# An adaptive-norm block with attention and eight experts: one load issued by ScalarE, the first transposes ahead of the biases, the last down products tile by tile

## The chip, the cores and the metric

The kernel runs on the 8 cores of one Trainium2 chip. Each core takes 256 of the 2,048 tokens and does all of the block for them; nothing passes between cores. The time is that of the slowest core, in device microseconds. Core engines are named TensorE (PE), VectorE (DVE), ScalarE (ACT), GpSimd (POOL) and SyncE (SP); an engine carries out its instructions in the order in which they are written, and waits on semaphores.

## The reference

With c of 128 elements per batch row, six vectors come from one product, and the block is two modulated parts, an attention over groups of 4 tokens and a mixture of 8 experts:

```python
mod = (_silu(L0_c) @ L0_wmod).reshape(L0_c.shape[0], 6, 1, -1)
sa, ca, ga, sb, cb, gb = (mod[:, 0], mod[:, 1], mod[:, 2], mod[:, 3], mod[:, 4], mod[:, 5])
ga = (2 * (ga >= 0) - 1) * jnp.maximum(jnp.abs(ga), 0.25)
gb = (2 * (gb >= 0) - 1) * jnp.maximum(jnp.abs(gb), 0.25)
h = _layernorm(x, axis=-1) * (1 + ca) + sa
x = x + ga * _L0_attn_ref(h, ...)
h = _layernorm(x, axis=-1) * (1 + cb) + sb
x = x + gb * _L0_ffn_ref(h, ...)
```

The attention multiplies h twice, by `proj_qk_w` (with a bias) and then by `in_proj_w` (with a bias), for q and k, and likewise for v. The expert part computes `silu(h @ gate) * (h @ up)` and then `@ down` for each of the 8 experts (width 512), all in float32, and sums them with router weights.

## The kernel before

Everything on a core is 128 partitions high. Its 256 tokens are two tiles of 128 (`TILES = 2`), x with a few columns of biases is one load of 128x264.

**Loads.** SyncE issues all loads, in the order x, `attn_qk_sb` (the q-k weights), `mod_a_sb` (shift and scale weights of the first part, 128x256, L270). It then waits for the last two (L271, L272) and issues `attn_v_sb`, `late_sb` and the eight expert loads of 768 KB (L273 to L276).

**Front part.** TensorE starts with eight idle matmuls (`warm`, L441: products of zeros that nobody reads). It then forms the joint weights: `qk_w` times the two halves of `in_wT_qk` (L541), which gives one matrix each for q and k in PSUM (`joint_ps`). The next two matmuls (L546) are the first shift and scale from `mod_a_sb` and `c_silu`. Behind them stand one idle matmul (`WARM["mod"]`, L548), two matmuls for the biases of q and k (L550), the two transposes of the normalised x (`xn`, L556), two more idle matmuls (`WARM["h"]`), and the q and k matmuls (L562, L563). VectorE computes the layernorm and `xn` (L786), adds the modulation into `mods` (L789), copies the joint weights from PSUM to `a_qkv` (L791) and makes the second tile of `hT` (L794); ScalarE, which has done nothing since `c_exp` (L376), makes the first tile of `hT` (L380). The q matmul waits for both tiles of `hT` and for `a_qkv`. Scores, softmax, the weighing of v, the output projection, the second norm and h2 follow in a chain from engine to engine.

**Expert part.** TensorE goes through 16 pairs of 2x128 columns (`PAIRS`), two pairs an expert: gate and up products of pair p, then the down product of pair p - 3 (`LAG`). From expert 3 on, the products are split into three (`three`, L463 to L465) with weights that ScalarE rounds to `w_hi` (L359) and GpSimd subtracts to `w_lo` (L253). ScalarE does the rounding between its silus, by a table that says after which pair how many parts are to be rounded (`HI_AT`): two of them, of expert 3, directly after the silu of pair 0. Each waits for its expert's load, and everything behind it on ScalarE waits with it.

**Last expert.** Its token weights are already in its up products, so its down products (`down_last`, L443 to L454) go straight into two sums, `last_ps[0]` and `last_ps[1]`, one a tile. Pair 14 does tile 0 and then tile 1, pair 15 the same, each two matmuls. VectorE adds each tile to the rest when it is complete (`take_last`, L769). SyncE stores tile 0 (L278), ScalarE tile 1 (L435).

A float32 matmul is two passes of its columns in the trace: a count of x4 is two matmuls. The idle matmuls and biases are 128 columns wide.

Of the kernel before, what the change touches and what calls it, by code (L numbers as in the profile page):

```python
# [26 lines left out]
ACT = mybir.ActivationFunctionType  # L27
# [27 lines left out]
LAG = 3  # L55
# [6 lines left out]
WARM = {"start": 8, "mod": 1, "h": 2, "k": 1, "x1": 1, "x2": 3, "h2": 2}  # L62
# [9 lines left out]
def adaln_block(nc, xs, mod_a, attn_qk, attn_v, late, experts, out_t):  # L72
# [19 lines left out]
    with ExitStack() as ctx:  # L92
# [174 lines left out]
        def _(sp):  # L267
            sp.dma_start(x[:, :], xs).then_inc(x_in, 16)
            sp.dma_start(attn_qk_sb[:, :], attn_qk).then_inc(attn_qk_in, 16)
            sp.dma_start(mod_a_sb[:, :], mod_a).then_inc(mod_a_in, 16)  # L270
# [80 lines left out]
        def _(act):  # L351
# [21 lines left out]

            act.preload_act_table(ACT.Exp)
            act.wait_ge(x_in, 16)
            act.activation(c_exp[:, :], col(C_COL), ACT.Exp, scale=-1.0).then_inc(c_exp_done, 1)  # L376

            act.wait_ge(mod_a_ready, 1)
# [59 lines left out]
        def _(pe):  # L438
# [4 lines left out]
            def down_last(p):  # L443

                first = 2 * (p % PAIRS_E)
                if p == IN_PARTS:
                    pe.wait_ge(cwB_ready, E // 2)
                pe.wait_ge(act_done, p + 1)
                for t in range(TILES):
                    for c in range(2):  # L450
                        last = pe.matmul(last_ps[t], w_raw[:, E - 1, 2, tile(first + c)], act_f[:, p % RING, c * N + t * P:c * N + (t + 1) * P],  # L451
                                         start=p == IN_PARTS and c == 0, stop=p == PAIRS - 1 and c == 1)
                    if p == PAIRS - 1:
                        last.then_inc(last_up, 1)  # L454
# [93 lines left out]
            warm(WARM["mod"], m_ps[1])  # L548
            for i in range(2):
                last = pe.matmul(wide(bias_ps, i), in_wT_qk[:, tile(i)], col(QK_B).to_broadcast([P, P]), start=True, stop=True)  # L550
            last.then_inc(bias_up, 1)

            pe.wait_ge(ident_set, 1)
            for t in range(TILES):
                pe.wait_ge(xn_ready, t + 1)
                pe.transpose(xT_ps[t][:, 0:P], xn[:, t, :], ident[:, :]).then_inc(xT_up, 1)  # L556
            warm(WARM["h"], m_ps[1])

# [66 lines left out]
            for p in range(PAIRS + LAG):  # L625
# [14 lines left out]
                if 0 <= p - LAG < SPLIT_PAIR:  # L640
                    down(p - LAG)
                elif SPLIT_PAIR <= p - LAG < IN_PARTS:
                    down_split(p - LAG)
                elif p >= LAG:
                    down_last(p - LAG)
                if p == PE_AT["cwT"]:
# [3 lines left out]
                    last.then_inc(cwT_up, 1)  # L650

        @block.vector
        def _(dve):
# [136 lines left out]
            dve.wait_ge(a_qk_up, 1)  # L790
            dve.tensor_copy(a_qkv[:, 0:2 * D], joint_ps[:, 0:2 * D]).then_inc(a_qk_ready, 1)  # L791
# [104 lines left out]
```

## Time and profile before

| what | us |
|---|---|
| median of 3 runs | 64.67 (64.34 to 64.78) |
| the profiled execution's own time | 64.89 |
| span of its slowest core (core 2) | 63.2 |
| spans of the 8 cores | 62.3 to 63.2 |
| TensorE busy on core 2 | 58.6 (93%) |
| VectorE, ScalarE, GpSimd busy | 33.4, 31.3, 32.3 |

The page describes one execution on its slowest core; the timeline and the chain can be asked for each core. A start is in microseconds from the span's start. The time around the span is 64.89 - 63.2 = 1.69 us. Busy TensorE says little here, as idle matmuls count as busy.

### The profile page before, as it was taken

To read this page: it belongs to the slowest core of one execution; us is meant where nothing else is said; L and a number is where in the kernel's file an instruction comes from. 1 tells how busy PE (TensorE), PEld (TensorE's weight loads), DVE (VectorE), ACT (ScalarE), POOL (GpSimd) and SP (SyncE) were. 2 spreads that over 40 slices of the span, in tenths; PEclk is the share of its full clock that TensorE was granted. 3 is DMA by queue.
4 is the path that set the end of the run, shared out by engine and by line. 5 is a ranking of instruction groups with operands and counts; after the bars stand their busy time and mean duration, and the time that the engine had idled before them with its cause. 6 is when DMAs were issued, how large, how long until landed. Compare 5 with 4: busy or idle time off the path is not lost.

```text
span 63.2 us, 1129 instructions; the slowest of 8 cores (62.3 to 63.2 us)
## 1 busy us (share of the span) xinstructions
PE 58.6 (93%) x384; PEld 52.9 (84%) x384; DVE 33.4 (53%) x95; ACT 31.3 (50%) x62; POOL 32.3 (51%) x52
## 2 busy tenths in 40 slices
PE   2999999989988999899999999999999999999940
PEld 3998889978977987588878988989999999999930
DVE  1153518481734680598344337754575786884540
ACT  5400343372422309999699485655467646703000
POOL 4955805600082000000999999999589993403000
PEclk9999999999999999999999999999999999999999
DMA  0741938999999999995100000000000000000002
GB/s 0 213 77 17 284 54 196 346 280 327 323 276 300 314 300 319 319 370 226 48 0 0 10 0 5 0 0 0 0 5 0 0 0 0 10 0 0 0 0 83
DMA packets 2166, 7.43 MB, mean 118 GB/s; under 512 B 240, under 2 KB 1008, under 8 KB 2160
## 3 DMA queue, kind: packets, MB, share of 16 engines
q1 hardware_dynamic: 2016, 7.29, 38.3%
q10 hardware_dynamic: 144, 0.07, 0.4%
q8 instruction: 3, 0.05, 0.3%
q14 instruction: 3, 0.02, 0.1%
HBM read 7.22 MB, written 0.13 MB: 116 GB/s over the span
## 4 chain that ended last, share of the span: by engine, by line
PE 54%; DMA 31%; SPq 5%; ACT 3%; DVE 2%; issue 2%; DVEq 0%
DMA w_raw<-experts 26%; PE e L458 9%; DMA mod_a_sb<-mod_a 6%; PE u L458 5%; PE u L465 4%; PE g L465 4%; PE g L464 4%; PE u L464 4%; PE u L463 4%; PE g L463 4%; PE e L465 3%; PE e L464 3%; PE e L463 3%; PE m L451 3%; PE g L458 3%; PE m L638 3%
## 5 line engine op out<-in xcount | busy, mean ns | idle before, releaser
L253 POOL TENSOR_TENSOR w_lo<-w_raw,w_hi 128x512 fp32r<-128x512 f32 x14 | 17.6, 1284 | 10.5 <-ACT w_hi L359 10.5
L372 ACT ACTIVATE silu_g<-g 128x512 f32<-128x512 f32 x16 | 9.5, 592 | 5.2 <-PE g L465 3.6
L359 ACT ACTIVATE w_hi<-w_raw 128x512 fp32r<-128x512 f32 x14 | 8.1, 620 | 2.6 <-DMA w_raw<-experts 2.5
L747 DVE TENSOR_TENSOR act_f<-silu_g,u 128x512 f32<-128x512 f32 x8 | 5.5, 687 | 6.3 <-ACT silu_g L372 3.3
L752 DVE TENSOR_TENSOR act_lo<-u,act_hi 128x512 fp32r<-128x512 f32 x8 | 5.5, 692 | 4.8 <-ACT act_hi L366 4.8
L441 PE MATMUL m<-idle 128*128 128x128 f32 x32 | 6.4, 353 | 1.1 <-DVE idle L772 1.1
L747 DVE TENSOR_TENSOR u<-silu_g,u 128x512 f32<-128x512 f32 x8 | 5.6, 697 | 2.8 <-PE u L465 2.4
L366 ACT ACTIVATE act_hi<-u 128x512 fp32r<-128x512 f32 x8 | 4.8, 596 | 3.9 <-DVE u L747 3.9
L458 PE MATMUL g<-h,w_raw 128*128 128x256 f32 x24 | 6.4, 388 | 0.2 <-ACT h L411 0.2
L441 PEld LDWEIGHTS m<-idle 128*128 128x128 f32 x32 | 5.7, 261 | 1.1 <-DVE idle L772 1.1
L262 POOL TENSOR_TENSOR acc<-acc,part 128x256 f32<-128x256 f32 x6 | 4.4, 736 | 4.2 <-DVE part L761 4.2
L458 PE MATMUL e<-act_f,w_raw 128*128 128x256 f32 x24 | 6.6, 396 | 0.0
L458 PE MATMUL u<-h,w_raw 128*128 128x256 f32 x24 | 6.3, 387 | 0.1
L463 PE MATMUL g<-h_hi,w_lo 128*128 128x256 f32 x20 | 6.3, 317 | 0.0
L465 PE MATMUL g<-h_lo,w_hi 128*128 128x256 f32 x20 | 5.6, 280 | 0.0
L464 PE MATMUL g<-h_hi,w_hi 128*128 128x256 f32 x20 | 5.6, 280 | 0.0
L458 PEld LDWEIGHTS g<-h,w_raw 128*128 128x128 f32 x24 | 4.3, 190 | 1.3 <-ACT silu_g L372 0.5
L458 PEld LDWEIGHTS u<-h,w_raw 128*128 128x128 f32 x24 | 4.4, 190 | 1.0 <-DVE act_f L747 0.5
L458 PEld LDWEIGHTS e<-act_f,w_raw 128*128 128x128 f32 x24 | 4.2, 189 | 1.0
L465 PE MATMUL e<-act_lo,w_hi 128*128 128x256 f32 x16 | 4.5, 280 | 0.0
L465 PE MATMUL u<-h_lo,w_hi 128*128 128x256 f32 x16 | 4.5, 280 | 0.0
L464 PE MATMUL u<-h_hi,w_hi 128*128 128x256 f32 x16 | 4.5, 279 | 0.0
(164 smaller groups left out, 124.4 us busy)
## 6 DMA issues: line engine op xcount, KB each, us to landing
w_raw<-experts SPq DMA_DIRECT2D x8, 768.0 KB, 16.8
late_sb<-late SPq DMA_DIRECT2D x1, 264.0 KB, 5.1
attn_qk_sb<-attn_qk SPq DMA_DIRECT2D x1, 192.0 KB, 3.5
attn_v_sb<-attn_v SPq DMA_DIRECT2D x1, 192.0 KB, 2.4
x<-xs SPq DMA_DIRECT2D x1, 132.0 KB, 2.2
mod_a_sb<-mod_a SPq DMA_DIRECT2D x1, 128.0 KB, 3.5
out_t<-acc SPq DMA_DIRECT2D x1, 64.0 KB, 1.6
out_t<-acc ACTq DMA_DIRECT2D x1, 64.0 KB, 1.6
```

The costliest lines, as they stand in the source:

```text
L253: eng.tensor_tensor(w_lo[:, e - FIRST_SPLIT, m, :], w_raw[:, e, m, :], w_hi[:, e - FIRST_SPLIT, m, :].bitcast(F32), ALU.subtract).then_inc ...
L262: return eng.tensor_tensor(acc[:, :], acc[:, :], part[:, e % 2, :], ALU.add)
L359: act.activation(w_hi[:, e - FIRST_SPLIT, m, :], w_raw[:, e, m, :], ACT.Copy).then_inc(w_hi_done, 1)
L366: act.activation(act_hi[:, p % RING, :], u_ps[p % 2][:, :], ACT.Copy).then_inc(hi_done, 1)
L372: act.activation(silu_g[:, p % 2, :], g_ps[p % 2][:, :], ACT.Silu).then_inc(silu_done, 1)
L441: pe.matmul(bank[:, 0:P], idle[:, :], idle[:, :], start=True, stop=True)
L458: return pe.matmul(out, w_raw[:, e, m, tile(chunk)], moving, start=first, stop=end)
L463: pe.matmul(out, w_lo[:, e - FIRST_SPLIT, m, tile(chunk)], hi, start=first, stop=False)
L464: pe.matmul(out, w_hi[:, e - FIRST_SPLIT, m, tile(chunk)], hi, start=False, stop=False)
L465: return pe.matmul(out, w_hi[:, e - FIRST_SPLIT, m, tile(chunk)], lo, start=False, stop=end)
L747: dve.tensor_tensor(out, silu_g[:, p % 2, :], u_ps[p % 2][:, :], ALU.mult).then_inc(act_done, 1)
L752: dve.tensor_tensor(act_lo[:, p % RING, :], u_ps[p % 2][:, :], act_hi[:, p % RING, :].bitcast(F32), ALU.subtract).then_inc(lo_done, 1)
```

## The change

There are five edits. The load of `mod_a_sb` is taken from SyncE and is ScalarE's first instruction, ahead of its table load; SyncE still waits for it before it issues `attn_v_sb`. The copy of the joint q-k weights into `a_qkv` moves from VectorE to ScalarE, ahead of the first tile of `hT`. The idle matmul behind the modulation goes. The two transposes of `xn` stand directly behind the modulation, and the two bias matmuls behind the transposes. The last expert's down products are all done in one piece at the end, first both pairs for tile 0, then both pairs for tile 1.

```diff
--- before.py
+++ after.py
@@ -59,7 +59,7 @@
 FIRST_SPLIT = 3
 HI_AT = {0: 2, 1: 4, 2: 7, 3: 10, 4: 12, 5: 13, 6: 14}
 
-WARM = {"start": 8, "mod": 1, "h": 2, "k": 1, "x1": 1, "x2": 3, "h2": 2}
+WARM = {"start": 8, "h": 2, "k": 1, "x1": 1, "x2": 3, "h2": 2}
 
 PE_AT = {"cwT": 4, "cwB": 5}
 
@@ -267,7 +267,6 @@
         def _(sp):
             sp.dma_start(x[:, :], xs).then_inc(x_in, 16)
             sp.dma_start(attn_qk_sb[:, :], attn_qk).then_inc(attn_qk_in, 16)
-            sp.dma_start(mod_a_sb[:, :], mod_a).then_inc(mod_a_in, 16)
             sp.wait_ge(attn_qk_in, 16)
             sp.wait_ge(mod_a_in, 16)
             sp.dma_start(attn_v_sb[:, :], attn_v).then_inc(attn_v_in, 16)
@@ -371,10 +370,13 @@
                     act.wait_ge(act_done, p - 1)
                 act.activation(silu_g[:, p % 2, :], g_ps[p % 2][:, :], ACT.Silu).then_inc(silu_done, 1)
 
+            act.dma_start(mod_a_sb[:, :], mod_a).then_inc(mod_a_in, 16)
             act.preload_act_table(ACT.Exp)
             act.wait_ge(x_in, 16)
             act.activation(c_exp[:, :], col(C_COL), ACT.Exp, scale=-1.0).then_inc(c_exp_done, 1)
 
+            act.wait_ge(a_qk_up, 1)
+            act.activation(a_qkv[:, 0:2 * D], joint_ps[:, 0:2 * D], ACT.Copy).then_inc(a_qk_ready, 1)
             act.wait_ge(mod_a_ready, 1)
             act.wait_ge(xT_up, 1)
             act.activation(hT[:, tile(0)], xT_ps[0][:, 0:P], ACT.Identity, scale=mods[:, CA:CA + 1], bias=mods[:, SA:SA + 1]).then_inc(h_by_act, 1)
@@ -440,18 +442,16 @@
                 for _ in range(n):
                     pe.matmul(bank[:, 0:P], idle[:, :], idle[:, :], start=True, stop=True)
 
-            def down_last(p):
-
-                first = 2 * (p % PAIRS_E)
-                if p == IN_PARTS:
-                    pe.wait_ge(cwB_ready, E // 2)
-                pe.wait_ge(act_done, p + 1)
+            def down_last():
+
+                pe.wait_ge(cwB_ready, E // 2)
                 for t in range(TILES):
-                    for c in range(2):
-                        last = pe.matmul(last_ps[t], w_raw[:, E - 1, 2, tile(first + c)], act_f[:, p % RING, c * N + t * P:c * N + (t + 1) * P],
-                                         start=p == IN_PARTS and c == 0, stop=p == PAIRS - 1 and c == 1)
-                    if p == PAIRS - 1:
-                        last.then_inc(last_up, 1)
+                    for p in range(IN_PARTS, PAIRS):
+                        pe.wait_ge(act_done, p + 1)
+                        for c in range(2):
+                            last = pe.matmul(last_ps[t], w_raw[:, E - 1, 2, tile(2 * (p - IN_PARTS) + c)], act_f[:, p % RING, c * N + t * P:c * N + (t + 1) * P],
+                                             start=p == IN_PARTS and c == 0, stop=p == PAIRS - 1 and c == 1)
+                    last.then_inc(last_up, 1)
 
             def exact(out, e, m, chunk, moving, first, end):
 
@@ -545,15 +545,14 @@
             for i in (SA, CA):
                 last = pe.matmul(wide(mod_a_ps, i), mod_a_sb[:, tile(i)], c_silu[:, :].to_broadcast([P, P]), start=True, stop=True)
             last.then_inc(mod_a_up, 1)
-            warm(WARM["mod"], m_ps[1])
-            for i in range(2):
-                last = pe.matmul(wide(bias_ps, i), in_wT_qk[:, tile(i)], col(QK_B).to_broadcast([P, P]), start=True, stop=True)
-            last.then_inc(bias_up, 1)
 
             pe.wait_ge(ident_set, 1)
             for t in range(TILES):
                 pe.wait_ge(xn_ready, t + 1)
                 pe.transpose(xT_ps[t][:, 0:P], xn[:, t, :], ident[:, :]).then_inc(xT_up, 1)
+            for i in range(2):
+                last = pe.matmul(wide(bias_ps, i), in_wT_qk[:, tile(i)], col(QK_B).to_broadcast([P, P]), start=True, stop=True)
+            last.then_inc(bias_up, 1)
             warm(WARM["h"], m_ps[1])
 
             pe.wait_ge(h_by_act, 1)
@@ -622,7 +621,7 @@
             warm(WARM["h2"], u_ps[0])
             pe.wait_ge(h2_by_act, 1)
             pe.wait_ge(h2_by_dve, 1)
-            for p in range(PAIRS + LAG):
+            for p in range(IN_PARTS + LAG):
                 if p < FIRST_SPLIT * PAIRS_E:
                     up(p)
                 elif p < PAIRS:
@@ -641,13 +640,12 @@
                     down(p - LAG)
                 elif SPLIT_PAIR <= p - LAG < IN_PARTS:
                     down_split(p - LAG)
-                elif p >= LAG:
-                    down_last(p - LAG)
                 if p == PE_AT["cwT"]:
                     pe.wait_ge(cw_ready, 1)
                     for t in range(TILES):
                         last = pe.transpose(m_ps[0][0:2 * E, tile(t)], cw_parts[:, t, :].bitcast(F32), ident[:, :])
                     last.then_inc(cwT_up, 1)
+            down_last()
 
         @block.vector
         def _(dve):
@@ -787,8 +785,6 @@
             dve.wait_ge(mod_a_up, 1)
             dve.wait_ge(small_set, 1)
             dve.tensor_tensor(mods[:, :], mod_a_ps[:, 0:2 * P:P], zero_one[:, :], ALU.add).then_inc(mod_a_ready, 1)
-            dve.wait_ge(a_qk_up, 1)
-            dve.tensor_copy(a_qkv[:, 0:2 * D], joint_ps[:, 0:2 * D]).then_inc(a_qk_ready, 1)
             dve.wait_ge(mod_a_ready, 1)
             dve.wait_ge(xT_up, 2)
             dve.tensor_scalar(hT[:, tile(1)], xT_ps[1][:, 0:P], mods[:, CA:CA + 1], mods[:, SA:SA + 1], ALU.mult, ALU.add).then_inc(h_by_dve, 1)
```

TensorE's rows at the start of the program, before (L441 is `warm`, L546 the modulation, L550 the biases, L556 the transposes, L562 the q matmul):

```order
L541 MATMUL u<-attn_qk_sb 128x256
L546 MATMUL g<-c_silu,mod_a_sb 128x128 x2
L441 MATMUL m<-idle 128x128
L550 MATMUL m<-x,attn_qk_sb 128x128 x2
L556 MATMUL u<-ident,xn 128x128
L556 MATMUL g<-ident,xn 128x128
L441 MATMUL m<-idle 128x128 x2
L562 MATMUL e<-hT,a_qkv 128x256
```

The same place in the changed kernel, where the lines are L443, L546, L554, L552 and L561:

```order
L541 MATMUL u<-attn_qk_sb 128x256
L546 MATMUL g<-c_silu,mod_a_sb 128x128 x2
L552 MATMUL u<-ident,xn 128x128
L552 MATMUL g<-ident,xn 128x128
L554 MATMUL m<-x,attn_qk_sb 128x128 x2
L443 MATMUL m<-idle 128x128 x2
L561 MATMUL e<-hT,a_qkv 128x256
```

Three matmuls that stood between the modulation and the transposes are gone from there: one idle matmul altogether, the two biases to behind the transposes, ahead of the two idle ones.

ScalarE's first rows before, from its branch into the block to the q bias addition:

```order
L350 UNCONDITIONAL_BRANCH
L374 ACT_TABLE_LOAD
L376 ACTIVATE c_exp<-x 128x1
L380 ACTIVATE hT<-u,mods 128x128
L381 ACTIVATE hT<-u,mods 128x64
L384 ACTIVATE q<-e,b_qk 128x256
```

And in the changed kernel:

```order
L349 UNCONDITIONAL_BRANCH
L373 DMA mod_a_sb<-mod_a 128x256
L374 ACT_TABLE_LOAD
L376 ACTIVATE c_exp<-x 128x1
L379 ACTIVATE a_qkv<-u 128x256
L382 ACTIVATE hT<-u,mods 128x128
L383 ACTIVATE hT<-u,mods 128x64
L386 ACTIVATE q<-e,b_qk 128x256
```

The load stands first, and the copy of the joint weights between `c_exp` and the first tile of `hT`.

TensorE's last products, with the bank numbers (m0 is the sum of tile 0, m1 of tile 1), before:

```order
L465 MATMUL e0<-act_lo,w_hi 128x256
L451 MATMUL m0<-act_f,w_raw 128x128 x2
L451 MATMUL m1<-act_f,w_raw 128x128 x2
L451 MATMUL m0<-act_f,w_raw 128x128 x2
L451 MATMUL m1<-act_f,w_raw 128x128 x2
```

And in the changed kernel:

```order
L465 MATMUL e0<-act_lo,w_hi 128x256
L452 MATMUL m0<-act_f,w_raw 128x128 x4
L452 MATMUL m1<-act_f,w_raw 128x128 x4
```

The same eight matmuls stand there, those of tile 0 first.

## Rows read from the trace of the kernel before

**Rows 1.** Span and mean granted clock of cores 0, 2 and 5.
```profile
core 0: 63.0 us, clock 1.000
...
core 2: 63.2 us, clock 1.000
...
core 5: 62.3 us, clock 1.000
```

**Rows 2.** Chain of waits, core 2: start us, us, what.
```profile
1.68 3.48 DMA mod_a_sb<-mod_a
...
7.52 16.22 DMA w_raw<-experts
...
23.77 1.15 ACT w_hi L359 x2
...
58.96 1.80 PE m L451 x16
```

**Rows 3.** Timelines of cores 0, 2 and 5 (last two rows), first expert matmuls.
```profile
19.99 1.13 PE L458 MATMUL g<-h,w_raw 128*128 128x256 f32 x4 [0.16 <-ACT h L411]
...
19.48 1.13 PE L458 MATMUL g<-h,w_raw 128*128 128x256 f32 x4 [0.16 <-ACT h L411]
...
19.23 1.13 PE L458 MATMUL g<-h,w_raw 128*128 128x256 f32 x4 [0.16 <-ACT h L411]
...
22.60 1.15 ACT L359 ACTIVATE w_hi<-w_raw 128x512 fp32r<-128x512 f32 x2 [1.61 <-DMA w_raw<-experts]
```

**Rows 4.** Timeline, core 2, first 8 us: start, length, engine, line, operation [idle before].
```profile
1.68 0.42 SPq L270 DMA_DIRECT2D mod_a_sb<-mod_a  x1
...
2.98 0.20 ACT L376 ACTIVATE c_exp<-x 128x1 f32<-128x1 f32 x1 [0.92 <-DMA x<-xs]
...
4.75 1.22 PE L541 MATMUL u<-attn_qk_sb 128*128 128x256 f32 x2
...
4.80 0.60 DVE L786 TENSOR_SCALAR xn<-x,moments,rstd 128x128 f32<-128x128 f32 x2 [0.85 <-POOL rstd L286]
...
5.77 0.75 PE L546 MATMUL g<-c_silu,mod_a_sb 128*128 128x128 f32 x4
...
6.56 0.16 DVE L789 TENSOR_TENSOR mods<-g,zero_one 128x2 f32<-128x2 f32 x1 [1.15 <-PE g L546]
...
6.63 0.41 DVE L791 COPY a_qkv<-u 128x256 f32<-128x256 f32 x1
...
6.92 0.14 PEld L556 LDWEIGHTS u<-ident,xn 128*128 128x128 f32 x1
...
7.40 0.46 ACT L380 ACTIVATE hT<-u,mods 128x128 f32<-128x128 f32 x1 [4.21 <-PE g L556]
...
8.03 0.67 PE L562 MATMUL e<-hT,a_qkv 128*128 128x256 f32 x2 [0.18 <-ACT hT L380]
```

**Rows 5.** Chain of waits, core 0, the two bias matmuls.
```profile
7.26 0.45 PE m L550 x4
```

**Rows 6.** DMA issues, core 2 (three rows) and core 7: median us to landing last.
```profile
x<-xs SPq DMA_DIRECT2D x1, 132.0 KB, 2.2
...
attn_qk_sb<-attn_qk SPq DMA_DIRECT2D x1, 192.0 KB, 3.5
...
attn_v_sb<-attn_v SPq DMA_DIRECT2D x1, 192.0 KB, 2.4
...
attn_qk_sb<-attn_qk SPq DMA_DIRECT2D x1, 192.0 KB, 2.6
...
mod_a_sb<-mod_a SPq DMA_DIRECT2D x1, 128.0 KB, 4.1
```

**Rows 7.** Timeline, core 2, end of the span.
```profile
57.59 0.69 DVE L747 TENSOR_TENSOR act_f<-silu_g,u 128x512 f32<-128x512 f32 x1 [0.93 <-PE u L465]
...
60.41 0.73 DVE L769 SCALAR_TENSOR_TENSOR acc<-m,gates,acc 128x128 f32<-128x128 f32 x2 [0.46 <-PE m L451]
...
61.17 0.37 ACTq L435 DMA_DIRECT2D out_t<-acc  x1
```

## The prediction

> **What bounds the kernel now.** I read the cores first, then the chain of work that ended last, then the timeline around each place that the change touches. The reader is to see in the spans [rows 1] that no core stands out: 63.2 us on core 2, 63.0 on core 0, 62.3 on core 5. The slowest core sets the time, so an edit has to help each of the slow ones.
>
> The first matmul of the expert stage starts at 19.99 on core 0, 19.48 on core 2 and 19.23 on core 5 [rows 3]. From it to the end of the span it is 63.0 - 19.99 = 43.0 us on core 0, 62.3 - 19.23 = 43.1 on core 5, but 63.2 - 19.48 = 43.7 on core 2. So cores 0 and 5 are set by how early the front part (norm and attention) ends, and then by 43 us of TensorE work. Core 2 has another limit, which the chain names [rows 2]: the third load ends at 1.68 + 3.48 = 5.16, SyncE goes on, and the load of expert 3, the chain's 16.22 us from 7.52 on, is there at 23.77, where ScalarE has waited to round its first weights. The next silu stands behind that on ScalarE, and TensorE behind the silu. On core 5 the same rounding starts at 22.60 [rows 3], 22.60 - 19.23 = 3.37 us after the first expert matmul, and costs nothing. On core 2 it starts 23.77 - 19.48 = 4.29 us after, and costs 43.7 - 43.0 = 0.7. So some 4.29 - 0.7 = 3.6 us are free, and each microsecond above costs one. Core 2's end is its arrival plus 63.2 - 23.77 = 39.4 us.
>
> Both limits start in the first 8 us, and there I read the timeline [rows 4]. TensorE multiplies for q and k at 4.75 and for shift and scale at 5.77, then does one idle matmul and the two bias matmuls, and loads weights for the first transpose at 6.92. Its second operand xn was ready at 4.80 + 0.60 = 5.40, so the transposes stand there for TensorE's order alone. hT follows at 7.40, the q matmul at 8.03.
>
> **The transposes ahead of the biases.** One idle and two bias matmuls go from ahead of them. The two bias matmuls are four passes of 0.45 us in all [rows 5], 0.1125 a pass. Six passes are 0.67 us, and the first transpose comes at 6.92 - 0.67 = 6.25. xn (5.40) covers that with 0.85 us. hT also needs the modulation, whose addition ends at 6.56 + 0.16 = 6.72 [rows 4]. hT followed the first transpose by 7.40 - 6.92 = 0.48, which gives 6.73, so both arrive together and hT gains the whole 0.67. The q matmul gains less: after the transposes (weights at 6.25, the first matmul a pass later at 6.36, two passes to 6.58) TensorE now has the biases and two idle matmuls, eight passes or 0.9 us, so it is free at 7.48. hT would let it start at 8.03 - 0.67 = 7.36. It starts at 7.48: a gain of 0.55 us. Bounds: 0.67 if the order costs nothing. At the low end, the passes may still run at the slower of TensorE's two levels: 512 columns took 1.22 us at 4.75, at the 1.2 GHz level, and 0.67 at 8.03, at 2.4 GHz [rows 4]. The eight passes are 1,024 columns, or 1.1 us more, and the gain becomes a loss of 0.55. I take 0.55 gained, since the shift and scale matmuls just ahead (four passes in 0.75 us [rows 4]) already end fast.
>
> **The joint weights copied by ScalarE.** VectorE's copy of 256 columns, 0.41 us [rows 4], goes, and with it what stood ahead of the other half of hT. ScalarE copies the same at the end of the q-k product, 4.75 + 1.22 = 5.97. The nearest row of ScalarE, hT with 128 columns, took 0.46 [rows 4]; between that and twice that the copy ends at 6.43 to 6.89, against hT's start at 6.73. So it costs 0 to 0.16, and I take 0, the end at that nearest row. If the q-k weights came 0.3 us later than here, this cover would be gone.
>
> **mod_a on ScalarE's queue.** SyncE loses one issue of 0.42 us [rows 4]. ScalarE gets one ahead of its table load, and behind that load it waited 0.92 us for x [rows 4], which covers the 0.42. What gains is SyncE's wait, which holds attn_v, late and all experts. On core 2 q-k lands at 1.21 + 3.5 = 4.7 and mod_a at 5.16, so if q-k lands as before SyncE is free 0.45 earlier. On core 7 q-k needed 2.6 and mod_a 4.1 [rows 6]: 3.8 against 5.8, or 2.0 earlier. Bounds are 2.0 gained and, should q-k now be the one held up for as long as mod_a was there (1.21 + 4.1 = 5.3), 0.15 lost. I take 0.45, core 2's own row. The expert loads are issued one behind the other after that, so I carry it over to expert 3: 23.77 - 0.45 = 23.3. attn_v takes 2.4 us [rows 6] and landed near 5.2 + 2.4 = 7.6 on core 2; its first matmul stands behind those of q and k, which start at 8.03. With 0.45 and 0.55 moved it is at 7.15 against 7.48, so it stays covered. The shift and scale matmuls gain next to nothing: the q-k product runs until 5.97, after mod_a's landing already.
>
> The Trainium skill ("DMA: Bandwidth & Descriptors", section "Issuing engines are not separate DMA queues") says that starting DMAs on several engines saves only the sequencer's issue time, which speaks against more than a small gain. By it the term would be the one issue of 0.42 us; by the landings of core 2 it is 0.45, and by those of core 7 it would be 2.0.
>
> **The last expert's down products tile by tile.** The same eight matmuls, 16 passes, 1.80 us [rows 2]. Tile 0 is complete after 8 passes rather than 12, so its addition starts 0.45 earlier than 60.41 [rows 7] and its store with it. Tile 1 is complete after all 16, as before, and its store, issued by ScalarE at 61.17 [rows 7], is the last. The addition of tile 1 already begins as tile 0's ends (two in 0.73 us), so nothing waits there. I take 0. Bounds: 0.1 gained if the two stores disturb each other now; against it, the second pair's product is wanted 0.45 us into the stretch, at 59.4, and it is ready at 57.59 + 0.69 = 58.28 [rows 7], so no loss. The middle of the kernel is the same work in the same order.
>
> **The sum**, against the profiled execution: 64.89 us, a span of 63.2 and 1.69 around it. The front-limited core: 63.0 - 0.55 = 62.45. Core 2: 63.2 - 0.45 = 62.75. The slowest is then 62.75, which gives 64.45; without a straggling expert load it is 62.45, which gives 64.15. The profiled execution lies 0.22 above the median of 64.67, by about as much as core 2 stands above the front-limited cores, so I read the median as the case without a bad straggler and forecast **64.2 us**, 0.7% less. A measurement of this kernel can tell about 1%, 0.65 us, from no change.
>
> **Rivals.** (1) The expert loads take over as the bound. For it: the front moves by more than the loads do, so the free 3.6 us shrink on every core, and core 5 is at 3.37. Against: core 0 has no wait there. 64.45, taken as 64.5.
> (2) The landings get much quicker, as q-k's did on core 7, so that all cores have a front like core 5's and no late expert: 62.3 - 0.55 = 61.75, hence 63.5. Against: on core 7 the transfer asked for last was the slow one, and q-k is now last.
> (3) The changed order is covered, for instance since q-k lands later by what the order gives: 64.7.
> (4) Slower: x lands late, because mod_a's rows move in among its own. x had the engines alone before. The place is TensorE's wait for xn, now directly behind the modulation. The cover is 0.85 us and the gain 0.55, so from x late by 1.4 us it is a loss. At the price of mod_a's landing on core 7 against x's on core 2 (4.1 - 2.2 = 1.9 us [rows 6]) xn comes at 5.40 + 1.9 = 7.30, the q matmul at 7.30 + 0.11 + 0.22 + 0.90 = 8.53 against 8.03: 0.5 later, and core 0's 63.0 becomes 63.5, or 65.2. On this the Trainium skill ("DMA: Bandwidth & Descriptors", section "Queues, rings and completion order") says that each DMA engine takes turns between its queue rows packet by packet, so x would share from its first packets. No row of this trace has two queues at once at the start.
>
> **How the numbers follow.** The forecast 0.40, (1) 0.27, (2) 0.18, (3) 0.07, (4) 0.08. The likeliest one's own range is 63.9 to 64.4. The range reaches down to (2) and up past (1) and (3): 63.4 to 64.9, which leaves out (4) and a part of (2). Faster by over 1% is below 64.02: all of (2) and somewhat under half of the forecast, 0.36. Slower by over 1% is above 65.32: the upper half of (4), 0.04. The rest, 0.60, is within 1%.
>
> **What would show it.** In the profile after: attn_v issued by SyncE near 4.8 on a core like core 2; ScalarE's copy ended before the modulation is added; hT 0.67 us earlier against the shift and scale matmuls, the q matmul 0.55; the first expert matmul 0.55 earlier by the median of the cores, and 43.0 us from it to the end; the round of expert 3's first weights waiting for its load on more cores than before; tile 0's addition near 1.2 us ahead of tile 1's end, the last store unmoved against TensorE's end. It is wrong if the x landing rises past 4 us, if the first expert matmul moves by under 0.3, or if the stretch from it to the end grows by over 0.5 on several cores.

## The result and the profile after

The changed kernel takes 64.07 us by the median (63.87 to 64.08), the kernel before 64.78 in the same comparison: a ratio of 0.989, 95% interval 0.984 to 0.994. One of the five runs, 71.63 us long at a granted clock of 0.84 to 0.85 on four cores, is left out of range and ratio, as slower runs are in the third group of experiments, and in the first two groups every run, those of the kernel before too, took some 2 us longer, with a mean granted clock of 0.95 to 0.98 on the cores. The forecast was 64.2, range 63.4 to 64.9. The profiled execution took 64.05, with a slowest span of 62.3 on core 5. The cores that answer to [rows 1]:

```profile
core 0: 61.6 us, clock 1.000
...
core 2: 62.0 us, clock 1.000
...
core 5: 62.3 us, clock 1.000
```

Core 0 gained 1.4 us and core 2 1.2, while core 5, the fastest before, did not move and is now the slowest. The first expert matmuls on the same cores, and on core 5 the first rounding of expert 3's weights, as in [rows 3]:

```profile
18.68 1.13 PE L458 MATMUL g<-h,w_raw 128*128 128x256 f32 x4 [0.16 <-ACT h L413]
...
19.02 1.13 PE L458 MATMUL g<-h,w_raw 128*128 128x256 f32 x4 [0.16 <-ACT h L413]
...
19.39 1.13 PE L458 MATMUL g<-h,w_raw 128*128 128x256 f32 x4 [0.16 <-ACT h L413]
...
22.50 1.15 ACT L358 ACTIVATE w_hi<-w_raw 128x512 fp32r<-128x512 f32 x2 [1.34 <-DMA w_raw<-experts]
```

From there to the end it is 61.6 - 18.68 = 42.9 us on core 0, 43.0 on core 2 and 42.9 on core 5, as on the undisturbed cores before. Core 2's extra 0.7 is gone. Everything else happened in the front.

The table gives starts in us, each the mean of the 8 cores, worked out from the timeline of each core. It is what the experiments are read by as well.

| mean start | before | after |
|---|---|---|
| x there (`c_exp`) | 3.19 | 3.70 |
| attn_v issued by SyncE | 5.55 | 4.47 |
| shift and scale matmuls | 5.81 | 5.52 |
| weights for the first transpose | 7.05 | 6.16 |
| second tile of hT | 7.65 | 6.90 |
| q matmul | 8.16 | 7.54 |
| first expert matmul | 19.61 | 18.96 |
| rounding of expert 3's first part | 22.39 | 21.35 |
| ScalarE's store behind the last matmul | 0.41 | 0.40 |

Core 2's front in the timeline, which answers to [rows 4]:

```profile
0.79 0.40 ACTq L373 DMA_DIRECT2D mod_a_sb<-mod_a  x1
...
1.22 1.28 ACT L374 ACT_TABLE_LOAD   x1 [1.22 <-PEq L885]
...
4.11 0.20 ACT L376 ACTIVATE c_exp<-x 128x1 f32<-128x1 f32 x1 [1.60 <-DMA x<-xs]
...
4.73 0.33 SPq L272 DMA_DIRECT2D attn_v_sb<-attn_v  x1
...
4.76 1.15 PE L541 MATMUL u<-attn_qk_sb 128*128 128x256 f32 x2
...
5.74 0.61 PE L546 MATMUL g<-c_silu,mod_a_sb 128*128 128x128 f32 x4
...
5.93 0.60 DVE L784 TENSOR_SCALAR xn<-x,moments,rstd 128x128 f32<-128x128 f32 x2 [0.85 <-POOL rstd L285]
...
5.94 0.38 ACT L379 ACTIVATE a_qkv<-u 128x256 f32<-128x256 f32 x1 [1.63 <-PE u L541]
...
6.39 0.14 PEld L552 LDWEIGHTS u<-ident,xn 128*128 128x128 f32 x1 [0.23 <-issue]
...
6.45 0.15 DVE L787 TENSOR_TENSOR mods<-g,zero_one 128x2 f32<-128x2 f32 x1
...
6.83 0.46 ACT L382 ACTIVATE hT<-u,mods 128x128 f32<-128x128 f32 x1 [0.50 <-PE u L552]
...
7.03 0.41 DVE L790 TENSOR_SCALAR hT<-g,mods 128x128 f32<-128x128 f32 x1 [0.43 <-PE g L552]
...
7.65 0.60 PE L561 MATMUL e<-hT,a_qkv 128*128 128x256 f32 x2
```

ScalarE's load is issued beside x and its table load comes 0.43 later. x is there at 4.11, where it was at 2.98, so xn is ready at 5.93 + 0.60 = 6.53 and no longer at 5.40. The transposes now wait for xn, not for TensorE's order: the weights of the first are loaded 0.23 us later than they could be, as soon as its half of xn is done, and those of the second at 6.58, behind the 6.53. The row calls that wait "issue"; the same wait on core 3 is put down to VectorE's xn in the matmul's row. The second tile of hT ends at 7.03 + 0.41 = 7.44 and the q matmul follows at 7.65 without a wait in its row: TensorE's own passes are last, as forecast. The copy of 256 columns by ScalarE took 0.38 us and was done at 6.32, half a microsecond ahead of hT.

On core 4 the same stretch runs at the lower of the two levels at first, 1.2 GHz, by the length of its rows:

```profile
6.17 0.23 PEld L552 LDWEIGHTS u<-ident,xn 128*128 128x128 f32 x1
...
6.81 0.77 PE L554 MATMUL m<-x,attn_qk_sb 128*128 128x128 f32 x4
...
7.13 0.41 DVE L790 TENSOR_SCALAR hT<-g,mods 128x128 f32<-128x128 f32 x1 [0.34 <-PE g L552]
...
7.86 0.60 PE L561 MATMUL e<-hT,a_qkv 128*128 128x256 f32 x2
```

The four bias passes take 0.77 us there by the row, against 0.61 at 2.4 GHz on core 2, and the q matmul starts 7.86 - 6.17 = 1.69 us behind the transpose's weights, against 1.26 on core 2. Cores 1 and 7 are like it: on these three the shift and scale matmuls ahead take 1.06 us, where core 2's take 0.61, and the first transpose does not wait for xn.

The loads by core, the DMA issues of core 2 (two rows) and of core 7, as in [rows 6]:

```profile
x<-xs SPq DMA_DIRECT2D x1, 132.0 KB, 3.3
...
attn_qk_sb<-attn_qk SPq DMA_DIRECT2D x1, 192.0 KB, 3.5
...
attn_qk_sb<-attn_qk SPq DMA_DIRECT2D x1, 192.0 KB, 3.1
...
mod_a_sb<-mod_a ACTq DMA_DIRECT2D x1, 128.0 KB, 3.1
```

mod_a lands after 3.1 us from an issue 0.9 us sooner, and q-k after 3.1. x needs 3.3 where it needed 2.2. On seven cores SyncE issues attn_v between 4.08 and 4.73. On core 5 q-k needed 4.3, and the chain of that core shows what follows:

```profile
1.20 4.29 DMA attn_qk_sb<-attn_qk
...
5.51 3.43 DMA attn_v_sb<-attn_v
...
8.98 0.49 PE g L566 x2
...
58.15 1.80 PE m L452 x16
```

attn_v is issued at 5.51, takes 3.4 us, and holds the matmul behind q and k until 8.98. Its q matmul, at 7.63, is level with core 2's 7.65, and yet it starts the experts last. In time this is worth 0.1 us here, since cores 4 and 7, which began at the lower level, end at 62.2.

The end of the span on core 5, as in [rows 7]:

```profile
59.55 0.35 SPq L277 DMA_DIRECT2D out_t<-acc  x1
...
59.97 0.35 DVE L767 SCALAR_TENSOR_TENSOR acc<-m,gates,acc 128x128 f32<-128x128 f32 x1 [0.45 <-PE m L452]
...
60.35 0.36 ACTq L437 DMA_DIRECT2D out_t<-acc  x1
```

Tile 0 is stored at 59.55, 0.80 us ahead of tile 1's store at 60.35 (0.38 before). The last matmul ends at 58.15 + 1.80 = 59.95 and ScalarE's store follows 0.40 later, as it did.

### The profile page after: what moved, and what is told of

Same layout as the page of the kernel before. It is cut to its first block, busy times and chain, and to the rows that moved or that the text cites. A ratio compares the mean times of both kernels' runs of the same rounds, so it can differ in the third digit from the quotient of the medians.

```text
span 62.3 us, 1125 instructions; the slowest of 8 cores (61.4 to 62.3 us)
## 1 busy us (share of the span) xinstructions
PE 57.3 (92%) x382; PEld 52.2 (84%) x382; DVE 33.1 (53%) x94; ACT 31.6 (51%) x63; POOL 32.3 (52%) x52
## 4 chain that ended last, share of the span: by engine, by line
PE 77%; DMA 12%; DVE 3%; POOL 1%; issue 1%; ACT 1%; SPq 1%; DVEq 0%; ACTq 0%
PE e L458 10%; PE g L458 9%; PE u L458 8%; DMA attn_qk_sb<-attn_qk 7%; DMA attn_v_sb<-attn_v 6%; PE g L464 4%; PE u L464 4%; PE g L463 4%; PE u L463 4%; PE u L465 4%; PE g L465 4%; PE e L464 3%; PE e L463 3%; PE e L465 3%; PE m L452 3%; PE m L637 3%
## 5 line engine op out<-in xcount | busy, mean ns | idle before, releaser
L443 PE MATMUL m<-idle 128*128 128x128 f32 x30 | 6.0, 358 | 1.1 <-DVE idle L770 1.1
L443 PEld LDWEIGHTS m<-idle 128*128 128x128 f32 x30 | 5.4, 265 | 1.1 <-DVE idle L770 1.1
L285 POOL TENSOR_TENSOR rstd<-var_eps,minus_half 128x2 f32<-128x2 f32 x2 | 1.4, 723 | 6.4 <-DVE var_eps L674 6.4
L464 PE MATMUL e<-act_hi,w_hi 128*128 128x256 f32 x16 | 4.5, 280 | 0.0
```

The lines of the kernel that those rows point to most:

```text
L443: pe.matmul(bank[:, 0:P], idle[:, :], idle[:, :], start=True, stop=True)
L464: pe.matmul(out, w_hi[:, e - FIRST_SPLIT, m, tile(chunk)], hi, start=False, stop=False)
```

## Experiments

Twelve kernels ran, in three groups of four, each group on one chip together with the kernel before. Times are compared inside a group, as ratios; the median of the kernel before is 66.81, 67.11 and 64.65 us in the three. Starts are means of the 8 cores of one profiled execution. The unedited changed kernel, profiled in three of them, has the q matmul at 7.54, 7.69 and 7.44 and the first expert matmul at 18.96, 19.06 and 18.80, so a difference of some 0.2 us between two traces can be that of two executions. The kernel before has one trace only, from none of the three groups. Where an interval is given as resampled, it is that of a ratio of two medians, by drawing the runs again 5,000 times.

### First group: the parts of the change

**e1_load_only**, the kernel before with the load on ScalarE:

```diff
-            sp.dma_start(mod_a_sb[:, :], mod_a).then_inc(mod_a_in, 16)
...
+            act.dma_start(mod_a_sb[:, :], mod_a).then_inc(mod_a_in, 16)
             act.preload_act_table(ACT.Exp)
```

> The kernel before with one edit, the load of mod_a issued by ScalarE. Theory O (the order of the front carries the gain, as the prediction has it): the first expert matmul stays at 19.5 to 19.6 on the mean of the cores (19.61 before), the slowest span falls only where expert 3's load was late, time 64.5 to 64.8. Theory L (the earlier landing carries half of it): the shift and scale matmuls start at 5.5 on the mean instead of 5.81, the first expert matmul at 19.3, time 64.3 to 64.4. Both: SyncE issues attn_v near 4.4 instead of 5.55, and x lands near 3.7 instead of 3.2.

66.78 us against 66.81: ratio 1.000, resampled 0.998 to 1.005. SyncE issues attn_v at 4.28 by the mean, and on no core does the rounding of expert 3 wait any longer (20.78, directly behind the first silu). By the starts alone theory L would have looked right: the shift and scale matmuls are at 5.37 and the first expert matmul at 19.12, half a microsecond ahead of the older trace. But they start at 5.45 and 5.50 with SyncE's load in this group, so about 0.1 us of it can be the load, and the ratio leaves no room for the 0.3 to 0.5 us that theory L had. The load does what it says for SyncE, and in the time nothing of it shows.

**e2_order_only**, the kernel before with TensorE's order changed:

```diff
-            warm(WARM["mod"], m_ps[1])
-            for i in range(2):
-                last = pe.matmul(wide(bias_ps, i), ...)
-            last.then_inc(bias_up, 1)
             pe.wait_ge(ident_set, 1)
             for t in range(TILES):
...
+            for i in range(2):
+                last = pe.matmul(wide(bias_ps, i), ...)
+            last.then_inc(bias_up, 1)
```

> The kernel before with one edit, the transposes directly behind the modulation, the idle matmul gone, the biases behind. The load stays on SyncE, the copy of the joint weights on VectorE. Theory O: the first transpose 0.67 earlier than before (mean near 6.4), the q matmul 0.4 to 0.55 earlier (mean 7.6 to 7.75; 7.75 if VectorE's copy ahead of the second tile of hT counts), first expert matmul near 19.1, time 64.2 to 64.3. Theory L: the q matmul gains only 0.3, first expert matmul near 19.3, and expert 3's load binds on more cores, time 64.5 or more.

66.05 against 66.81: ratio 0.988, resampled 0.985 to 0.994, which is all that the whole change brings (0.989). The q matmul starts at 7.18 by the mean, 1.73 us behind the shift and scale matmuls, where it is 2.35 in the kernel before: 0.62 us less, even with VectorE's copy in place. The kernel before has no trace in this group; against e1_load_only, which has one, the step is 2.29 to 1.72, or 0.57 us, and from the shift and scale matmuls to the first transpose it is 1.18 to 0.43. So it is at or a little above the upper end of the 0.4 to 0.55 expected. The ratio of e2_order_only to e1_load_only is 0.989, resampled 0.985 to 0.993. Theory O stands: the order carries the gain.

**e3_after_load_on_sp**, the changed kernel with the load as SyncE's third:

```diff
             sp.dma_start(attn_qk_sb[:, :], attn_qk).then_inc(attn_qk_in, 16)
+            sp.dma_start(mod_a_sb[:, :], mod_a).then_inc(mod_a_in, 16)
...
-            act.dma_start(mod_a_sb[:, :], mod_a).then_inc(mod_a_in, 16)
```

> The changed kernel with the load of mod_a back on SyncE as the third load. Theory O: first expert matmul within 0.1 of the changed kernel's 18.96, time within 0.2 of 64.07. Theory L: the first expert matmul 0.3 later (19.25), SyncE's attn_v near 5.55, expert 3's rounding waits on most cores and the stretch from first expert matmul to the end grows by 0.1 to 0.7 on some; time 64.4 to 64.6.

65.92 against 66.81: 0.987, resampled 0.983 to 0.993. Theory L said 0.3 us worse than the changed kernel; it is no worse. attn_v is issued at 5.34 and the rounding of expert 3 waits on all cores (21.43), 2.89 us behind the first expert matmul, and the stretch to the end does not grow (44.65 against 44.66 in e1_load_only). x lands at 3.07, and the q matmul comes 1.67 us behind the modulation.

**e5_after_last_by_pair**, the changed kernel with the last products pair by pair:

```diff
-            down_last()
+                elif p >= LAG:
+                    down_last(p - LAG)
```

> The changed kernel with the last down products pair by pair again. Prediction: 0 to 0.1 us slower, that is 64.05 to 64.2; ScalarE's store 0.41 us behind the last matmul as with tile by tile (0.41 in both traces), the end of the span no more than 0.1 later behind that store. Rival: the two stores disturb each other, the stretch from ScalarE's store to the end grows by 0.1 to 0.3, time 64.2 to 64.4.

66.14 against 66.81: 0.990, resampled 0.988 to 0.995, where the changed kernel has 0.989. ScalarE's store lies 0.38 behind SyncE's again, and its distance to the end of the span is 1.99 us by the mean (2.03 in e3_after_load_on_sp, tile by tile). The order of the tiles is worth nothing that shows. But this kernel has the load on ScalarE and e3_after_load_on_sp has it on SyncE: x at 3.67 against 3.07, the q matmul at 7.42 against 7.17. The ratio of the two is 0.997 for SyncE's load, resampled 0.994 to 1.001, so a loss by ScalarE's load may be there in the front, at the limit of what two traces can tell, and is not settled in the time.

### Second group: copy, idle matmuls, the place of the load

**a0_after_again**, the changed kernel unedited:

> The changed kernel unedited, for the same chip as the three beside it. 0.7 us less than the kernel before, x landing near 3.7, SyncE's attn_v near 4.4, q matmul at 7.4 to 7.6 on the mean of the cores.

66.40 against 67.11: 0.989, interval 0.986 to 0.993. x at 3.88, attn_v issued at 4.63, q matmul at 7.69, a little later than expected.

**e4_after_copy_on_dve**, the copy of the joint weights on VectorE again:

```diff
-            act.wait_ge(a_qk_up, 1)
-            act.activation(a_qkv[:, 0:2 * D], joint_ps[:, 0:2 * D], ACT.Copy).then_inc(a_qk_ready, 1)
...
+            dve.wait_ge(a_qk_up, 1)
+            dve.tensor_copy(a_qkv[:, 0:2 * D], joint_ps[:, 0:2 * D]).then_inc(a_qk_ready, 1)
```

> The changed kernel with the copy of the joint weights back on VectorE, ahead of the second tile of hT. If VectorE's copy counts: the second tile of hT 0.1 to 0.3 later (it was 6.63 on the mean with the copy on VectorE and 6.55 with it on ScalarE in two kernels that differ in it), the q matmul the same or 0.1 later, because TensorE's own passes end near then; time 0 to 0.1 us over the unedited one. Rival (the copy is a real part of the gain): the q matmul 0.3 later, time 0.3 over.

66.38: 0.990, interval 0.986 to 0.994; against the unedited one 1.000, resampled 0.996 to 1.003. The second tile of hT starts 1.39 us behind the shift and scale matmuls, as with ScalarE's copy (1.36). The copy's place costs and brings nothing.

**e6_after_no_idle**, `WARM["h"]` from 2 to 0:

> The changed kernel without the two idle matmuls behind the biases (a sum of zeros that nobody reads is left out). Prediction's step, that TensorE's own eight passes hold the q matmul and not hT: the q matmul 0.12 us earlier against the first transpose (1.38 behind it becomes 1.15 to 1.25), first expert matmul 0.1 to 0.2 earlier, time 0.1 to 0.2 less. Rival: hT holds it, no change. Second rival: with TensorE idle for up to 0.4 us there the slow level returns and later passes take twice as long, time 0.3 or more over.

66.30: 0.989, interval 0.985 to 0.992; against the unedited one 0.998, resampled 0.996 to 1.001. The q matmul starts 0.51 us behind the start of the second tile of hT, against 0.61: TensorE's passes had held it for 0.10 us, and now hT holds it. The second rival, a return to the lower level, did not show. But the stretch from the q matmul to the first expert matmul is 11.44 us against 11.37, so little of the 0.10 is left there, and in the time it can't be told from nothing.

**e7_after_load_late**, ScalarE's load written behind its table load:

```diff
-            act.dma_start(mod_a_sb[:, :], mod_a).then_inc(mod_a_in, 16)
             act.preload_act_table(ACT.Exp)
+            act.dma_start(mod_a_sb[:, :], mod_a).then_inc(mod_a_in, 16)
```

> The changed kernel with ScalarE's load behind its table load, that is issued at 2.07 instead of 0.79. If x is late by sharing with mod_a: x lands at 3.0 to 3.2 instead of 3.7 and xn is ready near 5.5. mod_a then lands at 4.5 to 5.5; if near 5.4, the front starts as in the kernel before. Time within 0.2 us of the unedited one either way; rival (x's later landing costs the full 0.6): 0.4 less.

66.31: 0.989, interval 0.985 to 0.993. The experiment did not do what it was made for. ScalarE's start on core 0:

```profile
0.80 1.28 ACT L373 ACT_TABLE_LOAD   x1 [0.80 <-PEq L885]
...
0.83 0.38 ACTq L374 DMA_DIRECT2D mod_a_sb<-mod_a  x1
```

The load goes out at 0.83, beside the running table load, not at 2.07 behind it. So x at 3.50 by the mean is no test of a later mod_a.

### Third group: what could beat it, and a late x

**a1_after_third**, the changed kernel unedited:

> The changed kernel unedited, for the same chip as the three beside it. 0.7 us less than the kernel before; x landing near 3.7, q matmul 1.3 to 1.4 behind the first transpose.

63.92 against 64.65: 0.988, interval 0.985 to 0.991, at the full clock. x at 3.73, q matmul at 7.44, first expert matmul at 18.80.

**e9_sp_load_no_idle**, the load on SyncE (the edit of e3_after_load_on_sp) and `WARM["h"]` at 0:

> The changed kernel with the load of mod_a back on SyncE, and without the two idle matmuls behind the biases (zeros that nobody reads). If the load edit is worth nothing or a little less (x lands 0.6 later by it) and the idle matmuls hold the q matmul by 0.1: first transpose 0.1 to 0.2 earlier than the unedited one, the q matmul 0.2 to 0.35 earlier, time 0.2 to 0.4 less. If the earlier start of the expert loads is worth something after all: expert 3's rounding waits on most cores and the time is the same or 0.3 over.

64.05: 0.990, interval 0.987 to 0.994; against the unedited one 1.002, resampled 0.999 to 1.006. The 0.2 to 0.4 us expected did not come. The gain over the kernel before is there without ScalarE's load, as in the first group. The q matmul is 0.09 us earlier (7.35), no more than the idle matmuls were worth in e6_after_no_idle, so SyncE's load brought nothing at q here. The first expert matmul is 0.16 later (18.96): from the q matmul to it are 11.61 us against 11.37, and 0.16 of the 0.24 is core 2, with 12.73. Core 2 shows why, first by its chain and then by TensorE's timeline:

```profile
1.68 3.81 DMA mod_a_sb<-mod_a
...
5.58 3.87 DMA attn_v_sb<-attn_v
```

```profile
7.16 0.67 PE L561 MATMUL e<-hT,a_qkv 128*128 128x256 f32 x2 [0.18 <-ACT hT L382]
...
9.49 0.49 PE L566 MATMUL g<-c_silu,attn_v_sb 128*128 128x128 f32 x2 [1.23 <-DMA attn_v_sb<-attn_v]
```

With the load on SyncE attn_v goes out at 5.58, lands at 9.45, and TensorE waits 1.23 us for it behind q and k. Its span of 62.9 is the longest, and this execution, 64.62, the slowest of the kernel's ten. On three other cores the weights wait 0.2 to 0.3 us for it, which does not reach the experts. In the three traces of the changed kernel itself only core 5 of the first one waits. So if the early load has a use once the order is changed, it is attn_v and not the experts; it is seen on one core of one execution, and no ratio shows it.

**e10_qk_behind_transposes**, e9_sp_load_no_idle with mod_a as SyncE's second load and the q-k weights as third, the joint product behind the transposes, and ScalarE's copy of it behind the first tile of hT (not shown in the cut):

```diff
             sp.dma_start(x[:, :], xs).then_inc(x_in, 16)
-            sp.dma_start(attn_qk_sb[:, :], attn_qk).then_inc(attn_qk_in, 16)
             sp.dma_start(mod_a_sb[:, :], mod_a).then_inc(mod_a_in, 16)
+            sp.dma_start(attn_qk_sb[:, :], attn_qk).then_inc(attn_qk_in, 16)
...
-            pe.wait_ge(attn_qk_in, 16)
-            pe.matmul(joint_ps[:, 0:2 * D], qk_w, in_wT_qk, start=True, stop=True).then_inc(a_qk_up, 1)
...
                 pe.transpose(xT_ps[t][:, 0:P], xn[:, t, :], ident[:, :]).then_inc(xT_up, 1)
+            pe.wait_ge(attn_qk_in, 16)
+            pe.matmul(joint_ps[:, 0:2 * D], qk_w, in_wT_qk, start=True, stop=True).then_inc(a_qk_up, 1)
```

> As the one with the load on SyncE and no idle matmuls, but mod_a is the second load and the q-k weights the third, and TensorE does the shift and scale matmuls first, then the transposes, then the joint product; ScalarE copies it behind the first tile of hT. The joint product's two passes of 256 columns leave the path to the transposes. If mod_a as second load lands at 3.8 to 4.9: shift and scale matmuls at 4.9 to 5.1 instead of 5.5, first transpose at 5.5 to 5.7, the q matmul at 6.8 to 7.0 held by ScalarE's copy, time 0.2 to 0.4 less than the one with SyncE's load. If the second load is as slow as the third: no gain.

64.12: 0.992, interval 0.988 to 0.996, and no gain over e9_sp_load_no_idle. The modulation does come sooner (4.76 by the mean) and so does the first transpose (5.67), as expected, but the q matmul, expected at 6.8 to 7.0, stays at 7.42. Core 7:

```profile
4.99 1.19 PE L543 MATMUL g<-c_silu,mod_a_sb 128*128 128x128 f32 x4
...
5.76 0.23 PEld L549 LDWEIGHTS u<-ident,xn 128*128 128x128 f32 x1
...
6.40 0.89 PE L551 MATMUL u<-attn_qk_sb 128*128 128x256 f32 x2
...
7.33 0.38 ACT L382 ACTIVATE a_qkv<-u 128x256 f32<-128x256 f32 x1 [0.37 <-PE u L551]
...
7.85 0.67 PE L561 MATMUL e<-hT,a_qkv 128*128 128x256 f32 x2
```

What left the path to the transposes came back as the path to `a_qkv`: the joint product at 6.40, its copy until 7.71, and then q, which ScalarE's copy was expected to hold, only sooner.

**e11_after_x_second**, x as SyncE's second load:

```diff
-            sp.dma_start(x[:, :], xs).then_inc(x_in, 16)
             sp.dma_start(attn_qk_sb[:, :], attn_qk).then_inc(attn_qk_in, 16)
+            sp.dma_start(x[:, :], xs).then_inc(x_in, 16)
```

> The changed kernel with x as SyncE's second load, behind the q-k weights, which makes x late on purpose. Prediction's rival 4, whose cover was 0.85 us from an x at 3.0: x lands at 4.3 to 4.8 instead of 3.7; xn is ready 2.42 us behind x, the first transpose follows at x + 2.45, so with x at 4.5 it is at 6.95 instead of 6.1 to 6.4, the q matmul 0.6 later, and the time 0.5 to 0.7 over the unedited one, level with the kernel before. Rival: x's landing is hidden behind TensorE's clock and matmuls, 0 to 0.2 over.

64.29: 0.995, interval 0.992 to 0.998, against 0.988 for the unedited one: 0.37 us more by the medians, 0.46 by the two ratios, which is under the 0.5 to 0.7 expected and not level with the kernel before. x lands 0.59 later (4.32 against 3.73), the first transpose 0.47 later (6.60 against 6.13), the q matmul 0.44, the first expert matmul 0.45. Core 3:

```profile
4.42 0.20 ACT L376 ACTIVATE c_exp<-x 128x1 f32<-128x1 f32 x1 [1.91 <-DMA x<-xs]
...
6.70 0.18 PEld L552 LDWEIGHTS u<-ident,xn 128*128 128x128 f32 x1 [0.33 <-issue]
...
7.99 0.60 PE L561 MATMUL e<-hT,a_qkv 128*128 128x256 f32 x2
```

The transpose's weights are loaded 2.28 us behind x. The mechanism of the fourth rival is there, and the changed kernel has little cover left: three quarters of this delay of x reach the experts (0.45 of 0.59), and 0.4 to 0.5 us of it the time.

## Why the prediction was right, and where it was not

**The order of the front** was forecast at 0.67 us at the first transpose and 0.55 at the q matmul. Measured from the shift and scale matmuls, the first transpose came 0.60 sooner (1.24 to 0.64 us) and the q matmul 0.33 (2.35 to 2.02) in the changed kernel. With the load on SyncE the same measure gives 0.62 and 0.68 at q (e2_order_only, e3_after_load_on_sp), against a trace from another group. Inside one group, from e1_load_only to e2_order_only, it is 0.75 and 0.57. So the term was right in mechanism and near in size, and the changed kernel did not get all of it. What is missing is read core by core. On seven cores of e3_after_load_on_sp the q matmul follows the shift and scale matmuls by 1.56 to 1.63 us. In the changed kernel it is 1.77 and 1.56 on cores 0 and 5, 1.91 to 2.10 on cores 2, 3 and 6, where the transposes wait for xn, and 2.14 to 2.33 on cores 1, 4 and 7, which don't wait for xn and start at the lower level. Counted from 1.63 (an estimate), x took 0.15 us of the mean and the lower level 0.24.

**The late x** stood among the rivals as a case of 1.9 us and as zero in the sum. It happened, at 0.51 us by the mean (3.19 to 3.70), and on cores 2, 3 and 6 the transposes wait for xn. "x had the engines alone before" was not so even then: q-k was issued at 1.21 and x was there at 2.98. The Trainium skill ("DMA: Bandwidth & Descriptors", section "Queues, rings and completion order") has the DMA engines take turns between queue rows packet by packet; x landing later on every group's mean as soon as mod_a goes out beside it, and not with the load on SyncE (3.06 to 3.17 where mod_a is its third load), agrees with it. The point from which it would lose, 1.4 us, was not reached; with x late by 1.13 against the kernel before (3.19 to 4.32), e11_after_x_second is still faster than it.

**The load** was the step that failed in size and in worth. SyncE was to be free 0.45 us sooner; it was 1.08, since q-k landed near 4.3 on seven cores. And those 1.08 us on the experts' loads brought nothing: e1_load_only is at 1.000, and the rounding of expert 3 starts only 2.8 to 2.9 us behind the first expert matmul by the mean where the load is SyncE's third, under the 3.6 us that the prediction itself had worked out as free. The prediction took core 2's late expert load for a second limit beside the front. It was one core in one execution: of the fourteen traces no other core is at 4.29 us or above. The 3.6 was also too small: core 2 of e10_qk_behind_transposes starts its rounding at 23.16, 3.95 us behind its first expert matmul at 19.21, and has 62.2 - 19.21 = 43.0 us to the end like the rest. Nor does "each microsecond above" cost one: 4.29 is 0.34 more than that, and cost 0.7. TensorE's products on core 2 of the kernel before, behind the late rounding:

```profile
24.34 1.03 PE L458 MATMUL u<-h,w_raw 128*128 128x256 f32 x4
...
25.45 1.13 PE L458 MATMUL g<-h,w_raw 128*128 128x256 f32 x4
...
26.69 1.13 PE L458 MATMUL u<-h,w_raw 128*128 128x256 f32 x4
...
27.66 1.03 PE L458 MATMUL e<-act_f,w_raw 128*128 128x256 f32 x4
```

They follow each other by 1.11, 1.24 and 0.97 us, and by 0.86 to 0.88 in e10_qk_behind_transposes: three late starts, 0.7 us in all. So the first rival, the expert loads as the new bound, had less ground than its 0.27. Part of core 0's and core 7's gain may still be mod_a's earlier landing: by the mean the shift and scale matmuls began at 5.81 before and 5.46 to 5.72 in the changed kernel's three traces, but also at 5.45 and 5.50 in kernels with SyncE's load, so these runs do not separate it. By the Trainium skill ("DMA: Bandwidth & Descriptors", section "Issuing engines are not separate DMA queues") starting DMAs on a second engine saves only the time of issuing. The issue is 0.42 us here and SyncE was free 1.08 sooner, so the measurement says more than the page; in the kernel's time it was worth nothing all the same.

**attn_v** was held to be covered at 7.15 against 7.48. On seven cores it was. On core 5 it landed at 5.51 + 3.43 = 8.94, which cost that core 0.4 us (19.39 - 7.63 = 11.76 from the q matmul to the experts, against 11.37 on core 2) and made it the slowest, 0.1 us above the next. The new q matmul left little room, as e9_sp_load_no_idle shows with the load back on SyncE.

**The copy and the tiles** were taken at zero and nothing of them shows (1.000 resampled 0.996 to 1.003; 0.990 against 0.989). For the tiles that compares two groups, as e5_after_last_by_pair ran without the unedited kernel beside it.

**TensorE's passes as the last thing ahead of q** held: 0.12 forecast, 0.10 by e6_after_no_idle, more where the lower level lasts. The bound of 1.1 us for that level came true in part, 1.69 against 1.26 us on core 4. It was set aside on core 2's row, 0.75 us for the shift and scale matmuls; on the kernel before's cores 0 and 1, two of the slowest, the same matmuls took 1.02 and 1.20. With ScalarE's load and x first they take 1.0 us or more on 21 of 64 cores, with mod_a as SyncE's third load on 6 of 32; whether the earlier landing brings them into the lower level is not shown.

**The signs it named.** On core 2 attn_v is issued at 4.73, ScalarE's copy ends at 6.32 ahead of the addition at 6.45, and 43.0 us lie between the first expert matmul and the end; that matmul is 0.48 earlier by the median of the cores. These came. Against the shift and scale matmuls of core 2, though, the first tile of hT came 0.54 sooner instead of 0.67 and the q matmul 0.35 instead of 0.55. Expert 3's rounding was to wait for its load on more cores than before; it waits on five, where it was seven. And x is there past 4 us on core 2 (4.11), which was named as a sign of being wrong: on that core the wait for x did become the limit of the transposes. By the mean it is 3.70.

**The sum** came out near 64.07 in part by luck. At the first expert matmul 0.55 was forecast and 0.65 measured (19.61 to 18.96). Of these, 0.29 lie ahead of the order, at the shift and scale matmuls (5.81 to 5.52), for which the forecast had next to nothing and which kernels with SyncE's load have too; 0.33 is the order, less what x and the lower level took; the rest is rounding and the stretch behind q. Open stays whether the load's edit is a net loss: with SyncE's load the q matmul is 0.25 us earlier in one group and no earlier than the idle matmuls explain in another, and the ratios (0.997 and 1.002) tell neither from nothing.

## What to carry to other kernels

Read for each core what an engine's next instruction had ready while it did something else; moving work that is only wanted later from ahead of it is worth its passes, here nearly all of the gain. An early load helps only where its landing ends a wait, and it takes time from the load beside it, so price both landings. Read more than one core before setting a bound aside: three of eight ran the shortened stretch at the lower level. When a front gets shorter, look at the loads that were just in time: where a new wait came, on one core in each of two executions, it was behind the q and k matmuls, not at the experts.

## What the hardware showed beyond this

A load written behind ScalarE's table load went out 0.03 us after the table load began (0.83 against 0.80), not at its end 1.28 us later. Written ahead of it, the load moved the table load's start from 0.79 to 1.22. Three loads of 452 KB in all landed at 3.6 (x), 3.9 (mod_a) and 4.3 (q-k) when two engines issued them on core 7, and at 2.9, 5.8 and 3.8 when one did. The place counted more than the tensor: as third load of SyncE, mod_a took 3.4 to 4.1 us on all eight cores of the kernel before, and q-k, third in e10_qk_behind_transposes, 3.6 to 4.3, where mod_a as second took 2.2 to 3.7. It is no rule for each core: q-k as second took 3.5 to 4.0 on four cores of the kernel before, and mod_a as third 2.4 on core 3 of e9_sp_load_no_idle. As ScalarE's first load mod_a took 2.8 to 3.5 in the first trace of the changed kernel. Why the third is mostly slow no run here shows.
